# Two narrow score tiles in one visit to one bank, with every engine's order written anew

**Profiler page.** One profiled execution on the slowest core, in us unless ns is written; L12 is line 12 of the kernel. 1 busy time (PEld: TensorE's weight loads), 2 busy tenths in 40 slices (PEclk: granted clock), 3 DMA queues, 4 the chain that ended last, 5 costly groups with the idle time before them and its releaser, 6 DMA issues.

```text
span 277.1 us, 5024 instructions; the slowest of 8 cores (272.8 to 277.1 us)
## 1 busy us (share of the span) xinstructions
PE 254.9 (92%) x1538; PEld 194.1 (70%) x1538; DVE 218.8 (79%) x540; ACT 225.6 (81%) x454; POOL 174.6 (63%) x180
## 2 busy tenths in 40 slices
PE   5988999779899899999999999999989999999980
PEld 2366876576477578668667867865867999868980
DVE  3897676486799998988999998899997565685463
ACT  4768989677989989998988999998799888746640
POOL 4289889295879568786766877687694600023661
PEclk9979999968999999999999999999999999999996
DMA  6739347999333547656604778049240191000001
GB/s 146 198 51 162 108 65 83 202 221 138 91 117 76 77 95 172 117 191 54 172 4 114 151 141 239 4 47 199 45 78 14 34 310 39 2 1 2 0 9 67
DMA packets 14666, 27.98 MB, mean 101 GB/s; under 512 B 2112, under 2 KB 3376, under 8 KB 14640
## 3 DMA queue, kind: packets, MB, share of 16 engines
q1 hardware_dynamic: 13872, 25.30, 44.9%
q0 software_dynamic: 432, 2.36, 2.9%
q10 hardware_dynamic: 336, 0.01, 0.1%
HBM read 23.87 MB, written 0.65 MB: 88 GB/s over the span
## 4 chain that ended last, share of the span: by engine, by line
PE 53%; POOL 12%; DVE 10%; ACT 9%; issue 8%; DMA 6%; SPq 1%; POOLq 0%; DVEq 0%; ACTq 0%
PE pa L694 10%; PE ps L737 10%; PE py L781 8%; PE po L794 6%; PE pp L770 5%; DMA tabs<-vec_d 5%; PE pp L756 4%; POOL ek L540 3%; POOL wt L332 3%; PE pa L706 2%; DVE ps L1565 1%; DVE lg L1580 1%; POOL qk L530 1%; POOL sq L517 1%; DVE lg L1591 1%
## 5 line engine op out<-in xcount | busy, mean ns | idle before, releaser
L540 POOL TENSOR_TENSOR ek<-tabs,kn 128x512 f32<-128x512 f32 (+3 forms) x64 | 61.0, 971 | 16.5 <-DVE lg L1580 14.4
L1591 DVE CUSTOM_DVE_ANT_0 lg<-lg,tabs,nco 128x512 f32<-128x512 f32 (+1 forms) x64 | 53.8, 864 | 6.6 <-DMA tabs<-vec_d 4.5
L694 PE MATMUL pa<-xt,wt 128*128 128x512 f32 x168 | 46.4, 416 | 0.6 <-ACT kn L1151 0.6
L737 PE MATMUL ps<-qk 64*128 64x512 f32 (+3 forms) x256 | 43.3, 457 | 3.6 <-DVE lg L1580 3.6
L1440 DVE TENSOR_TENSOR rm<-pa,tabs 128x512 f32<-128x512 f32 x56 | 37.5, 678 | 3.0 <-ACT sq L1143 2.6
L1565 DVE TENSOR_TENSOR ps<-ps,tabs 128x512 f32<-128x512 f32 (+3 forms) x64 | 30.3, 492 | 10.3 <-PE ps L737 9.7
L332 POOL TENSOR_TENSOR wt<-w_raw,wt 128x512 fp32r<-128x512 f32 x24 | 30.9, 1291 | 10.8 <-ACT wt L328 10.6
L530 POOL TENSOR_TENSOR qk<-rm 128x512 f32<-128x512 f32 x28 | 36.6, 1329 | 0.6 <-DVE rm L1440 0.6
L517 POOL TENSOR_TENSOR sq<-sq 128x512 f32<-128x512 f32 x15 | 19.4, 1295 | 27.0 <-ACT sq L1143 27.0
L1160 ACT ACTIVATE lg<-lg,qb 128x512 f32<-128x512 f32 (+3 forms) x64 | 33.5, 555 | 3.1 <-DVE lg L1580 2.9
L1168 ACT ACTIVATE pr<-lg,nmax 128x512 f32<-128x512 f32 (+1 forms) x64 | 35.7, 558 | 0.2
(11 more groups left out here) (205 smaller groups left out, 471.6 us busy)
## 6 DMA issues: line engine op xcount, KB each, us to landing
tabs<-vec_d SPq DMA_DIRECT2D x22, 512.0 KB, 8.8
w_raw<-wqkv SPq DMA_DIRECT2D x7, 512.0 KB, 5.4
w_raw<-wqkv SPq DMA_DIRECT2D x10, 256.0 KB, 7.2
wot<-wo SPq DMA_DIRECT2D x8, 256.0 KB, 5.0
tabs<-rope_w SPq DMA_DIRECT2D x28, 64.0 KB, 2.4
tabs<-vec_d SPq DMA_DIRECT2D x4, 256.0 KB, 9.8
tabs<-acc SPq DMA_DIRECT2D x12, 64.0 KB, 7.8
ffn_w<-wg POOLq DMA_DIRECT2D x1, 768.0 KB, 7.5
```

The costliest lines, as they stand in the source:

```text
L540: pool.tensor_tensor(ek[:, m % 4, 0:w], tab(g % 2, hh, E2_T, w), kn[:, hh, 0:w], ALU.mult).then_inc(ek_pool, 1)
L694: last = mm(pa[r][:, :], wproj(g, z, kt, a, r * P, (r + 1) * P), xt[:, kt, b, :], start=(n == 0), stop=(n == 3 * KT - 1))
L737: last = mm(ps[hh][:, 0:w], qk[row, g % 2, 2 * Q + part, TILES[n] * P:(TILES[n] + 1) * P], qk[row, g % 2, 2 * K + part, 0:w], start=(part ...
L1591: dve.tensor_tensor_reduce(lg[:, hh, at(n)], lg[:, hh, at(n)], tab(g % 2, hh, T3_T, w), head_nco(g, hh, 0), 3e38, ALU.add, ALU.min, nmax[: ...
```

**Timings so far.**

| | us |
|---|---|
| median of 3 runs | 278.27 (278.09 to 279.49) |
| the profiled execution | 278.98 |
| its span, slowest core (4) | 277.1 |
| spans of the eight cores | 272.8 to 277.1 |
| PE busy | 254.9 (92%) |
| ScalarE busy | 225.6 (81%) |
| VectorE busy | 218.8 (79%) |
| POOL busy | 174.6 (63%) |

**Reference program.**

```python
q, k, v = (cproj(Wq), cproj(Wk), cproj(Wv))          # complex, 16 heads x 64
qr, kr = q * phase, k * phase                        # rotation by position
s = einsum('bihd,bjhd->bhij', qr, conj(kr)).real
maha = maximum(qn + E*E * kn - 2.0 * E * s, 0.0) / V # E, V depend on |i - j| and the head
logits = coef * log1p(maha / nu) - 0.5 * DH * log(V)
A = softmax(where(causal, logits, -inf), axis=-1)
y = concatenate([out.real, out.imag], axis=-1) @ Wo  # out = A v
x = x + layernorm(attention(layernorm(x)))
x = x + layernorm(ffn(layernorm(x)))                 # silu(gate) * up, then down
```

**Change tried.** The two narrow tiles, `n` = 2 and 3, are 256 and 128 columns wide, 384 together, and fit in one bank. `scores` now takes a visit instead of a tile: `VISITS = ((0,), (1,), (2, 3))`. In the third visit PE makes both tiles, the narrower behind the wider one in the same bank, after one wait for `distance` of tile 1. `decay` of tile 2 waits until the four products of the visit are made, since VectorE and PE would otherwise work in one bank.

```diff
+VISITS = ((0,), (1,), (2, 3))
...
+        def score(hh, n):
+
+            o = width(n - 1) if n == NT - 1 else 0
+            return ps[hh][:, o:o + width(n)]
...
-            def scores(g, n):
-                c, w = counts(g), width(n)
...
+            def scores(g, visit):
+
+                c, tiles = counts(g), VISITS[visit]
...
-                pe.wait_ge(x_dve, c[8] + HH * n)
...
+                pe.wait_ge(x_dve, c[8] + HH * tiles[0])
+                for n in tiles:
+                    for part in range(2):
+                        for hh in range(HH):
...
-                dve.wait_ge(s_rdy, counts(g)[8] + m + 1)
-                tt(ps[hh][:, 0:w], ps[hh][:, 0:w], tab(g % 2, hh, E_T, w), ALU.mult).then_inc(t_dve, 1)
+                dve.wait_ge(s_rdy, counts(g)[8] + m + 1 + (HH if n == NT - 2 else 0))
+                tt(score(hh, n), score(hh, n), tab(g % 2, hh, E_T, w), ALU.mult).then_inc(t_dve, 1)
```

Besides, the lists of all five engines are written anew. The instructions are the same ones, moved. On the SP queue the beginning reads now:

```diff
             load_v(1)
+            load_wo(1)
             load_weights(1)
+            load_wo(0)
+            load_v(2)
             store_decay()
-            load_wo(1)
+            load_weights(2)
+            first_tables(0, 0, 2)
+            load_v(3)
             store_third()
-            first_tables(0, 0, 2)
-            load_weights(2)
-            load_v(2)
-            load_v(3)
+            first_tables(1, 0, 2)
             load_v(4)
+            load_v(5)
+            first_tables(0, 2, 3)
+            load_weights(3)
+            load_rope(2)
```

More of the change, by code:

```diff
@@ L724, in first_norm_q @@
                 last.then_inc(nq_rdy, 1)
-            def scores(g, n):
-                c, w = counts(g), width(n)
-                if n == 0:
+            def scores(g, visit):
+                c, tiles = counts(g), VISITS[visit]
+                if tiles[0] == 0:
                     pe.wait_ge(rot_pool, c[4] + 4)
-                if n == 0 and g == 0:
+                if tiles[0] == 0 and g == 0:
                     pe.wait_ge(rot_dve, 2)
                     pe.wait_ge(sq_act, c[4] + 4)
-                pe.wait_ge(x_dve, c[8] + HH * n)
[L734 to L740, removed]
+                pe.wait_ge(x_dve, c[8] + HH * tiles[0])
+                for n in tiles:
+                    for part in range(2):
+                        for hh in range(HH):
+                            row = slice(hh * DH, (hh + 1) * DH)
+                            last = mm(score(hh, n), qk[row, g % 2, 2 * Q + part, TILES[n] * P:(TILES[n] + 1) * P],
+                                      qk[row, g % 2, 2 * K + part, 0:width(n)], start=(part == 0), stop=(part == 1))
+                            if part:
+                                last.then_inc(s_rdy, 1)
             def values(g, half, turned=None):
@@ L905, in _ @@
             values(1, 0)
+            project(1, K, 0)
+            values(1, 1)
+            project(1, K, 1)
+            scores(0, 0)
             first_norm_q()
-            values(1, 1)
-            project(1, K, 0)
-            scores(0, 0)
             values(2, 0)
-            project(1, K, 1)
             values(2, 1)
@@ L914, in _ @@
             values(3, 0)
+            values(3, 1)
             scores(0, 2)
-            values(3, 1)
             norms_k(1)
-            scores(0, 3)
+            values(4, 0)
             project(1, Q, 0)
+            values(4, 1)
             project(1, Q, 1)
-            values(4, 0)
+            values(5, 0)
+            values(5, 1)
             norm_q(1)
-            values(4, 1)
+            turn(0, 0, 0, behind=5)
             project(2, K, 0)
+            turn(0, 0, 1, behind=5)
             project(2, K, 1)
             scores(1, 0)
-            values(5, 0)
-            values(5, 1)
+            turn(0, 0, 2)
+            turn(0, 0, 3)
+            attend(0, 0, 0)
+            attend(0, 0, 1)
             for g in range(1, G - 1):
@@ L1381, in _ @@
             silu(0, 0)
+            silu(0, 1)
+            hidden_high(0, 0)
             f_normal(1)
-            hidden_high(0, 0)
-            silu(0, 1)
-            f_high(1)
             hidden_high(0, 1)
@@ L1389, in _ @@
             silu(0, 3)
+            f_high(1)
             silu(0, 4)
@@ L1727, in _ @@
             first_rotate(Q, IS)
+            first_imaginary(K)
+            third_vector()
+            angles(dve, 2)
             first_rotate(Q, IC)
-            first_imaginary(K)
-            bounds(0)
             first_imaginary(Q)
@@ L1734, in _ @@
             decay(0, 0, 1)
+            bounds(0)
             distance(0, 0, 0)
@@ L1816, in _ @@
             distance(7, 0, 1)
-            logits(6, 1, 2)
-            inverse(6, 0)
-            logits(6, 1, 3)
+            add_output(5, 0, 0)
             decay(7, 1, 0)
```

444 lines of the change are left out of this document (210 added, 234 removed).

**Outcome.** New time over old: 0.9652, so faster.

The changed kernel takes **268.95 us** (268.39 to 269.47), the kernel before 278.25 beside it on the same chip: the ratio is 0.9652, 95% interval 0.9626 to 0.9678. The forecast was 270.2. The profiled execution took 268.39, with a span of 266.6 us on its slowest core, core 3. In some executions of any of these kernels some cores show a much lower granted clock and take some per cent longer, so all times and ratios here leave those executions out, and of their traces only the other cores are read.

The account below looks back on a forecast made before the run. PE was taken to bound the loop, with VectorE setting the new order's pairs. Stretches 66.5 + 23.3 + 96.0 + 23.5 + 23.9 + 35.8 gave 269.0 us of span, hence 270.2 us; own range 267.5 to 272.5, 8 in 10 264.5 to 276.0.

Parts of the forecast that it names:

- The start: Until the second score tile of pair 1: 66.5 us forecast against 70.26 before, bounds 65.3 and 70.3.
- 0.8 us for waits: In the start: added because `scores(1, 1)` must wait for two pairs of VectorE steps after `scores(1, 0)`.
- the start stays: Rival: late loads on the SP queue keep pair 1's tile at 70.3; 3.8 us more, 274.0 us; chance 0.14.
- a tile after 69: Sign that the forecast is wrong: pair 1's 384-column score tile starting later than 69 us.
- PE alone sets the pace: Rival: pairs 2 to 5 take 23.3 us each and pair 1 21.5; 264.7 us in all; chance 0.13.
- 2.3 us for ScalarE: Pair 1: ScalarE placed 2.3 us late by late rotation tables ahead of `keep_norm_k(2)`, for which PE's projection waits.
- half of the `logits` as blocked: Pairs 2 to 5: four of eight `logits` per pair meet POOL, 4.2 us, within 24.0 us per pair.
- no slack: Argument against PE alone setting the pace: VectorE's 21.5 to 23.1 us of work per pair leave it none.
- The table loads: Pairs 2 to 5: ScalarE loads its table twice per pair instead of four times; 2.6 us less work, no path cost.
- the 0.6 that I added: Loop's end to the upper half's last product: PE meets returns of `add_output` and `exp(7, 1, 1)`; 23.3 becomes 23.9 us.
- The slower rival: If six of eight `logits` meet POOL, pairs take 26.6 us; 285.8 us in all; chance 0.05.
- no change: Rival: merged visit gives nothing as `decay` waits, shorter lag is paid back at the start; 277 to 279.6 us; chance 0.07.

Follow-up runs that it names:

- 9: Kernel with POOL's second rotation of pair 1's keys first, with VectorE's `angles(4)` and ScalarE's sines moved into pair 1, POOL's steps to its prologue's end: 269.6 us.
- kernels 1 and 2: 1: kernel before with the merged visit alone, 279.25 us. 2: changed kernel with the 128-column tile in its own visit again, 277.2 us.

**Why the prediction came out as it did.**

**The start, 66.5 forecast and 70.34 measured: this step failed.** What was to leave has left: no DMA ahead of the first `logits`, and on core 3 a granted clock of 1.00 from 53 to 70. The term that was mis-sized is "0.8 us for waits". PE waits 1.40 + 1.65 = 3.05 there, and 0.7 more at 36 us. Together that is 3.0 more than the 0.8, of the 3.8 us that are missing; the rest is not assigned. The first wait goes back to `rotated(1, K, 1)` on POOL, written behind `low_v(5)` and `whole_turns(4)`; moving that one line gave 1.6 us at this tile, by the median of the cores. I had looked for what VectorE does, not for what POOL's list puts ahead of VectorE's release. The second goes back in part to `angles(4)`: I took it as moved away at no price, and it came back ahead of `rotate(2, K, ·)` and `decay(1, 0, ·)`, at 3.4 us instead of 1.4. That is the rule of the Trainium skill that the prediction cites (SBUF — State Buffer, Who interferes with whom) at an instruction I had not applied it to: `angles` reads two SBUF inputs, and the trace agrees, 1.77 and 1.64 beside POOL against 0.74 and 0.69 free. With `angles(4)` out of the start (9), 0.72 of that wait is left. And I summed on core 4, the one core whose clock was at half speed for most of 58 to 65. Most cores had no such stretch, and for them the 2.9 us of work brought forward are a loss (66.8 to 69.3).

The rival "the start stays" gave 70.3 for this tile, and 70.34 came, but not by its mechanism: no load was late, and on core 3 the clock did not fall. By the prediction's own sign, a tile after 69, the forecast of this stretch was wrong. The total lay within the forecast's own range because this miss and the one in the pairs cancel, and that is luck. "PE alone sets the pace" with the tile at 70.3 would have given 264.7 + 3.8 = 268.5 us, nearer to the 268.95 than the forecast is.

**Pair 1, 23.3 forecast and 21.8 measured.** The term "2.3 us for ScalarE" failed. The sines do end late (71.2), but PE has other work until it needs `keep_norm_k(2)`; it waits 0.29 and 0.44, both for VectorE.

**Pairs 2 to 5, 24.0 each forecast and 22.92 measured: this step failed too.** The forecast took half of the `logits` as blocked, 4.2 us per pair. By the groups by shape a pair's eight now cost 1.7 more than free ones (0.84 against 0.74 for 512 columns, 0.76 against 0.34 for 128, 0.71 against 0.61 for 384, 0.72 against 0.48 for 256). Its base was mis-read too. It took the means of two widths of before and got 3.1 per pair; with the other two, the pair's eight paid 2.6:

```profile
L1591 DVE CUSTOM_DVE_ANT_0 lg<-lg,tabs,nco 128x384 f32<-128x384 f32 x16 | 15.4, 962 | 0.0
...
L1591 DVE CUSTOM_DVE_ANT_0 lg<-lg,tabs,nco 128x256 f32<-128x256 f32 x16 | 10.1, 630 | 1.8 <-ACT lg L1160 1.8
```

The forecast's 22.4 less 2.6 plus 1.7 is 21.5, which is what VectorE is busy. And the placing failed by name: the four `logits` that were to be blocked, 512 and 384 columns of both heads, ran free in pairs 2 to 4, and those of 256 and 128 columns met POOL. In pair 3 (the last row is the second head's 256 columns):

```profile
118.92 0.74 DVE L1586 CUSTOM_DVE_ANT_0 lg<-lg,tabs,nco 128x512 f32<-128x512 f32 x1
...
121.83 0.61 DVE L1586 CUSTOM_DVE_ANT_0 lg<-lg,tabs,nco 128x384 f32<-128x384 f32 x1
...
129.79 0.74 DVE L1586 CUSTOM_DVE_ANT_0 lg<-lg,tabs,nco 128x512 f32<-128x512 f32 x1
...
130.46 0.61 DVE L1586 CUSTOM_DVE_ANT_0 lg<-lg,tabs,nco 128x384 f32<-128x384 f32 x1
...
131.00 1.48 DVE L1586 CUSTOM_DVE_ANT_0 lg<-lg,tabs,nco 128x256 f32<-128x256 f32 x1
```

So PE sets the pace, as the first rival said with 23.3, and adding work to PE showed it. The argument against that rival, "no slack", was half right: 1.45 us of idle time were there, yet two more products on VectorE cost 1.25.

PE's own 22.92 is below the forecast's 23.25. The merge took the 0.4 of work that I priced. The rest is not assigned. It came with the merge and not with the order, since PE is busy 23.5 in the kernel without the merge too; part of it may be stops too short for the profile to tell from work.

**The table loads.** "That is 2.6 us of a busy 22, and costs nothing on the path, since ScalarE is not the bound" does not hold for the new order: put back at two places, with the exponential between them, they cost 1.64 and 1.25 us per pair. What counted was not ScalarE's sum but what stands behind the loads, `keep_norm_k` at the one place and `distance` at the other. Whether the loads cost anything in the old order was not tried.

**Pair 6, the end and the rest**: 23.4, 23.3 and 36.1 for 23.5, 23.9 and 35.8. The gain of 4.9 us in the stretch behind the loop is the largest single one and came as summed, and the table of kernels 1 and 2 shows 3.4 us of it with the order alone; the 0.6 that I added for the returns of `add_output` and `exp(7, 1, 1)` did not show, since PE is busy in all of that stretch.

**The slower rival and "no change"** did not come, but the merge alone in the old order (1.0048) shows the mechanism that "no change" named: PE then waits longer for `distance`.

**What to carry to other kernels.**

Where two engines hand tiles back and forth through one bank, price a merge by both: what it saves on the one, and what waits go because the other has all its input sooner; here 0.4 and 0.37 us per pair, and nothing without an order that uses it. Before moving a step out of a stretch, list who is queued behind its result, on each engine and on the DMA queue. Idle time of an engine is room for more work only at the place where the engine is idle. And sum on a typical core as well as on the slowest: the slowest may be slow for a reason that the next kernel doesn't share.

**What was not expected of the hardware.**

Cores that run the same start show different granted clocks. In the stretch 58 to 65 of the kernel before, cores 2, 4 and 5, whose PE had been busy 2.2 to 2.7 of the 5 us ahead of it, show 0.81, 0.56 and 0.76, and the five others, busy 3.2 to 4.4, show 1.00. After the change two cores (4 and 7) show 0.76 in that stretch although their PE had been busy for the whole 5 us ahead of it. All eight cores have the same wait of 1.4 us inside the stretch, and six of them show 1.00. The two lose nothing by it: their projections behind that wait take longer (2.06 us for six matmuls on core 4, where core 3 takes 1.63), and PE then waits 0.72 and 0.71 for `distance` instead of 1.65. Their tile of pair 1 starts at 70.03 and 69.23, the six others' at 68.35 to 70.34. A slower clock in front of a wait was free here.
